# Graph-layer kernel: each product by the weights as two column tiles of 64

## The diff under test

In `post`, each product of a 128-column group is issued as two matmuls, h = 0 and 1: 64 columns of the strip as stationary operand each, all 128 columns of the weights moving, results to partitions h\*64 to h\*64+63 of the same place in `post_ps`. The transposes of sweep 3 and those of `turn` stay 128x128.

```diff
                     for n, (rows, w) in enumerate(terms):
-                        last = nc.tensor.matmul(to[:, t], rows[:, t * P:(t + 1) * P], w,
-                                                start=n == 0, stop=n == len(terms) - 1,
-                                                skip_group_check=True)
+                        for h in range(2):
+                            last = nc.tensor.matmul(
+                                to[h * D:(h + 1) * D, t],
+                                rows[:, t * P + h * D:t * P + (h + 1) * D], w, start=n == 0,
+                                stop=n == len(terms) - 1, skip_group_check=True)
                 last.then_inc(post_done, 1)
```

## The computation

```python
def _L0_gnn_ref(user_embs, adj, W):
    x = user_embs
    for k in range(2):
        agg = adj @ x
        x = jnp.tanh(jnp.concatenate([agg, x], axis=1) @ W[k])
    return x
def _L1_gnn_ref(t, x, A):
    Ax = A @ x
    outer = 0.01 * jnp.sum(x * Ax, axis=1, keepdims=True)
    return 1.0 - 0.1 * x - outer
def _L2_gnn_ref(x, A, left_weights, W0, b0, W1, b1, W2, b2):
    w = left_weights * A          # called with adj for both: adj squared
    for W, b in ((W0, b0), (W1, b1), (W2, b2)):
        x = w @ x
        x = x @ W.T + b
    return x
def _L3_gnn_ref(g_data, g_adj, W):
    a = g_adj + jnp.eye(n)
    dinv = a.sum(axis=1) ** (-0.5)     # 0 where the sum is not positive
    return (dinv[:, None] * a * dinv[None, :] @ g_data) @ W
# every layer: h = relu(layernorm(x)); x = x + layer(h, adj)
```

## Baseline

| | |
|---|---|
| time, median of 3 (lowest to highest) | 3232.61 us (3230.8 to 3232.61) |
| the profiled execution's own time / its span | 3232.73 us / 3230.9 us |
| TensorE matmuls busy | 3181.4 us, 98% |
| weight loads busy (overlap the matmuls) | 1095.4 us |
| VectorE / ScalarE busy | 988.9 / 1113.8 us |
| DMA queue of the units, share of 16 engines | 91.8% |
| granted TensorE clock | 1.000 |

### Profiler output for the unedited kernel

The page is one execution under the profiler, slowest core; times in us unless marked ns, Lnnn a source line. Parts: engine busy times, 40 slices in busy tenths (PEclk is TensorE's granted clock), DMA queues, the critical chain, the costliest instruction groups (busy, mean ns, idle before and its releaser), DMA issues.

```text
span 3230.9 us, 34405 instructions
## 1 busy us (share of the span) xinstructions
PE 3181.4 (98%) x14946; PEld 1095.4 (34%) x14946; DVE 988.9 (31%) x1525; ACT 1113.8 (34%) x888; POOL 28.0 (1%) x68
## 2 busy tenths in 40 slices
PE   7999999999999999999999999999999999999998
PEld 2333333333333333333333333333333333333332
DVE  2799899742211455221110000000000231110112
ACT  6000000000000005555586655576565443333320
POOL 0000000000000000000000000000000000000000
PEclk9999999999999999999999999999999999999999
DMA  9999999889888889898898988899888999999998
GB/s 405 422 415 421 415 408 362 326 296 364 334 326 322 296 331 394 332 330 327 304 393 335 348 328 305 319 386 344 329 329 300 370 389 397 402 407 401 404 395 360
DMA packets 160711, 1160.71 MB, mean 359 GB/s; under 512 B 17840, under 2 KB 18224, under 8 KB 19632
## 3 DMA queue, kind: packets, MB, share of 16 engines
q1 hardware_dynamic: 158544, 1153.77, 91.8%
q10 hardware_dynamic: 2016, 4.75, 0.4%
HBM read 1156.35 MB, written 2.10 MB: 359 GB/s over the span
## 4 chain that ended last, share of the span: by engine, by line
PE 92%; DMA 6%; DVE 2%; issue 0%; ACT 0%; SPq 0%; POOL 0%; DVEq 0%; POOLq 0%
PE shared_ps L563 71%; PE sum_ps L585 13%; DMA slots<-adj_units 6%; PE shared_ps L585 5%; DVE slots L823 2%; PE post_ps L660 2%; PE post_ps L657 0%; ACT slots L509 0%; PE turn_ps L624 0%; DVE scratch L735 0%; DVE resid L737 0%; POOL slots L417 0%; SPq L405 0%; PE turn_ps L631 0%; DVEq L364 0%
## 5 line engine op out<-in xcount | busy, mean ns | idle before, releaser
L563 PE MATMUL shared_ps<-slots,vecs 128*64 128x512 f32 x10752 | 2326.0, 593 | 2.5 <-DMA slots<-adj_units 1.8
L509 ACT ACTIVATE slots<-slots 128x2048 f32<-128x2048 f32 x544 | 1033.3, 1909 | 894.9 <-PE shared_ps L563 554.8
L563 PEld LDWEIGHTS shared_ps<-slots,vecs 128*64 128x64 f32 x10752 | 770.6, 137 | 1520.5 <-issue 1508.7
L823 DVE TENSOR_TENSOR slots<-slots 128x2048 f32<-128x2048 f32 x247 | 566.1, 2292 | 70.3 <-DMA slots<-adj_units 50.5
L585 PE MATMUL sum_ps<-slots,vecs 128*64 128x512 f32 x2080 | 459.6, 593 | 3.6 <-DMA slots<-adj_units 3.6
L801 DVE TENSOR_TENSOR sum_sb<-shared_ps,partial 128x512 f32<-128x512 f32 x35 | 24.2, 692 | 1159.3 <-PE shared_ps L563 1159.3
L585 PE MATMUL shared_ps<-slots,vecs 128*64 128x512 f32 x1504 | 341.3, 599 | 37.8 <-DMA slots<-adj_units 23.7
L585 PEld LDWEIGHTS sum_ps<-slots,vecs 128*64 128x64 f32 x2080 | 148.3, 137 | 295.6 <-issue 283.9
L793 DVE TENSOR_TENSOR partial<-sum_ps,partial 128x512 f32<-128x512 f32 x59 | 40.8, 691 | 643.8 <-PE sum_ps L585 411.8
L585 PEld LDWEIGHTS shared_ps<-slots,vecs 128*64 128x64 f32 x1504 | 105.5, 137 | 259.9 <-issue 180.7
L467 ACT ACTIVATE partial<-shared_ps 128x512 f32<-128x512 f32 x7 | 4.2, 598 | 428.4 <-PE shared_ps L563 428.4
(11 more groups left out here) (70 smaller groups left out, 445.3 us busy)
## 6 DMA issues: line engine op xcount, KB each, us to landing
slots<-adj_units SPq DMA_DIRECT2D x1100, 1024.0 KB, 7.4
out_rows<-resid ACTq DMA_DIRECT2D x8, 256.0 KB, 7.1
resid<-x_rows ACTq DMA_DIRECT2D x1, 1536.0 KB, 10.4
weights<-w_pairs ACTq DMA_DIRECT2D x1, 576.0 KB, 8.7
resid<-x_rows SPq DMA_DIRECT2D x1, 256.0 KB, 4.2
resid<-x_rows ACTq DMA_DIRECT2D x1, 256.0 KB, 4.4
bias_sb<-bias_rows ACTq DMA_DIRECT2D x1, 96.0 KB, 13.1
ident<-eye ACTq DMA_DIRECT2D x1, 64.0 KB, 12.7
```

Of the source, the lines that this page charges most:

```text
L509: nc.scalar.activation(slot, slot, ACT.Square).then_inc(squared, 1)
L563: last = nc.tensor.matmul(to[i * D:(i + 1) * D, g, :], vecs[:, (k - 1 + g) % 2, col * NT + 2 * q + b, :], slot[:, b, i * BANK:(i + 1) * BA ...
L823: nc.vector.tensor_tensor(row_sums[:, :, :], first, slot, ALU.add).then_inc(rows_added, 1)
```

## Expected

The prediction took TensorE to set the pace in the middle sweeps, DMA at the first sweep's end of the pipeline and the last stretch. Saving 30 x 0.1 = 3 us gave 3229.5 us, range 3223 to 3247 us.

## Measured

New time over old: 0.9961, so close to no change.

The kernel takes 3219.68 us (3218.37 to 3221.09) against 3231.91 us before (3230.8 to 3232.61), six runs each: a ratio of 0.9961, 95% interval 0.9951 to 0.9971. The medians differ by 12.2 us, so it is about 0.4% faster. The profiled spans are 3218.5 and 3230.9 us, both at a granted clock of 1.000.

What follows compares the result with a forecast made beforehand.

Steps and rivals of the forecast that it cites:

- what bounds the kernel: TensorE sets the pace in the middle sweeps; DMA leads the first sweep's end of the pipeline and the last stretch.
- the mechanism: In each post, some 0.2 us is fixed, for draining and refilling the pair of tiles; the change can remove it.
- the halves overlap: In a post, 16 half-wide records run in pairs, 8 x 0.108 us, adding nothing in moving work.
- The rival in which they run one after the other: Post halves do not overlap: 1.73 us instead of 1.09, some 24 us more, 3257 us; slower by over 0.2%: 0.23.
- the saving per post: 0.1 us saved at each of some 30 posts with weights where TensorE leads, 3 us in all.
- The earlier estimate: The 128 unit records take 27.62 us, 216 ns each with 512 moving columns.
- halving it: Per post, 0.1 us was taken of the 0.2 us, since some comes back if the halves overlap only in part.
- the upper bound of that sum: Over the 30 posts where TensorE leads, at most 30 x 0.23 = 7 us saved.
- which posts count: Of 48 posts with weights, some 30 lie where TensorE leads: sweeps 2, 4, 5 and most of 6.

## Review

### Why the forecast of almost no change was wrong

The measured time fell by 12.2 us (3231.91 to 3219.68); the prediction had 3229.5 us and called a change within 0.2% likeliest, with 3223 us as its lower bound.

**The main cause.** The unit matmuls run as two column tiles of 64. A full-width product between them makes TensorE change its tiling and change back, and at the change the overlap of one matmul with the next load is lost: the load path stood idle for 0.81 us ahead of a full-width post and for 0.26 us ahead of one in halves. That round trip costs 0.37 us, and posts in halves do without it; over the posts that count it makes the 12.2 us. With one of a post's four groups full-width again and the other three in halves the time was 3233.31 us, the whole saving gone; with full-width and halves in turn, two round trips, it was 3247.19 us, slower than with all four full-width. With four products of 32 columns for each group, narrower loads but again another tiling, it was 3229.43 us. The Trainium skill, "TensorEngine Tiling (Array Packing)", section Key Properties, says that changing the tiling mode, and not just the tile, drains TensorE. These runs agree: 0.37 us for a round trip to full width and 0.29 us for one to four tiles of 32 columns.

**Right: what bounds the kernel.** It was said that TensorE leads in the middle sweeps. By the start of the same post in both traces, the lead of the new kernel over the kernel before grew by 8.76 us over the 24 posts of sweeps 4 to 6, 0.365 us at each, and it was still there at the end.

**Right: the mechanism, and that the halves overlap.** Part of a post's time was read as a fixed price, for draining and refilling the pair of tiles, which the change can remove, and the half-wide records were expected to run in pairs. They do: 16 records took 0.87 us. The rival in which they run one after the other (3257 us) did not come true. The Trainium skill, "TensorEngine Tiling (Array Packing)", section Key Properties, says that different tiles can execute weight loads and matmuls in parallel; the 0.87 us agree.

**Wrong: the saving per post, the step that failed.** The sum went by 0.1 us for each of 30 posts; the runs showed 0.37 us. Two things made it too small. First, the fixed price was taken as 0.2 us, from the post's own row (1.09 us less 8 records at the pace of a further one). That row holds only part of a round trip. The way back is paid in the row behind: 128 unit records took 27.62 us after a full-width post and 27.47 us after one in halves. The earlier estimate took 27.62 / 128 = 216 ns as the units' steady pace and so hid those 0.15 us in the rate. In the chain of waits of the kernel before, a piece taken from the middle of a long run of units gives the pace:

```profile
1499.61 40.34 PE shared_ps L563 x188
```

That is 214.6 ns for a record, by which 128 take 27.47 us. The missing 0.15 us could have been seen there.

**Wrong: halving it.** Second, the 0.2 us was cut to 0.1 us, in case the halves overlap only in part or issue falls behind. Nothing in the rows asked for that: four 64-wide loads within 0.20 us spoke for full overlap. Measured, the saving was nearly four times the 0.1 us of the sum. Even the upper bound of that sum, 30 posts at 0.23 us or 7 us, lay below the 12.2 us measured.

**Partly wrong: which posts count.** Some 30 were counted, sweep 2 among them and sweep 1 not. In sweep 1 the lead grew by 2.25 us, nearly all of it from the third post on; TensorE led there too. In sweep 2 it grew by only 1.17 us over 8 posts, since behind six of them stands a full-width turn (a group of transposes): post and turn took 2.42 us before and 2.34 us after, as the turn still makes the round trip. With one full-width and three half-wide groups ahead of that turn, two round trips, it took 2.69 us. In sweep 7 DMA leads, as was said, and all but 0.1 us of what its posts gained was lost again. The errors in the count nearly cancel (12.3 us / 0.365 us = 34 posts' worth against 30); the sum by measured terms is 2.25 us in sweep 1, 1.17 us in sweep 2, 0.15 us just ahead of sweep 4's first post and 8.76 us in sweeps 4 to 6, 12.3 us.

**What stays open.** Why the round trip to 32-wide tiles is 0.08 us cheaper than that to full width was not separated. The turns and the transposes of sweep 3 were left full-width, and what they pay in this kernel was not tried by a run. The Trainium skill, "TensorEngine Tiling (Array Packing)", section Restrictions, says that column tiling rules out transpose mode for FP32 input; no run here shows it.

### What to carry to other kernels

Count TensorE's changes of tiling along its program, not its full-width instructions: each stretch in another tiling costs one round trip (0.37 us here) however short it is, and neighbours in the same tiling share one, so it can pay to rewrite a few odd products in their neighbours' tiling even though that doubles their instructions, as it did here. Read such a fixed cost from the start of the last undisturbed instruction before to the first undisturbed one after, taking the steady pace from a stretch without any interruption; the row of the odd instruction alone holds only part of it. And before multiplying by a count, look at each place: one with another odd instruction beside it, or with DMA in the lead, gives little.

### What the runs showed of the hardware that was not expected

A mix of tilings can be worse than either pure form: two full-width and four half-wide products per post took 1.57 us, against 0.87 us for all halves and, with the 0.15 us behind it, 1.24 us for all full-width. Matmuls with 128 moving columns keep two column tiles fully overlapped even though every one has its own weight load: 16 records in 0.87 us, 54 ns for a record, where the unit matmuls with 512 moving columns issue one each 215 ns.
